# Causal attention: the next image's units are given to the steps by TensorE time and query columns instead of by count

## What was changed

Before, slot number `at * len(beside) // of` was due after step number `at` of `of`, so that each step with t >= 1 got an equal count of slots. Now progress is counted in query columns of those steps, each slot has a cost (a table for the kinds that use TensorE, 0.4 for the others), and a slot is taken when the cost spent, with half its own, is no more than the share of columns done. A second slot that uses TensorE is not taken in the same step, except in the last step of the image. The order of the slots stays.

```diff
+C_COST = {"xt": 0.49, "qkv": 1.07, "turn": 0.44, "ot": 0.48, "proj": 0.93}
+C_QUIET = 0.4
+
+
+def c_cost(slot):
+
+    return sum(C_COST[e[0]] for e in slot if e[0] in C_COST) or C_QUIET
...
     for p in range(B):
         beside = (c_finish_slots(p - 1) if p else []) + (c_embed_slots(p + 1) + c_turn_slots(p + 1) if p + 1 < B else [])
-        at, of, taken = 0, sum(len(s) - 1 for s in SPANS), 0
+        of = sum(C_WIDTHS[q] - first for q in range(BLOCKS) for first, _ in SPANS[q][1:])
+        whole, spent, at, taken = sum(map(c_cost, beside)), 0.0, 0, 0
         for q in range(BLOCKS):
             for t in range(len(SPANS[q])):
                 events.append(("scores", p, q, t))
                 if t == 1 and (p or q):
                     events.append(("sums", p * BLOCKS + q - 1))
                 if t >= 1:
-                    at += 1
-                    while taken < at * len(beside) // of:
+                    at += C_WIDTHS[q] - SPANS[q][t][0]
+                    busy = False
+                    while taken < len(beside) and (at == of or spent + c_cost(beside[taken]) / 2 <= whole * at / of):
+                        banked = any(e[0] in C_COST for e in beside[taken])
+                        if banked and busy and at < of:
+                            break
+                        busy = busy or banked
                         events += beside[taken]
+                        spent += c_cost(beside[taken])
                         taken += 1
                 events.append(("weigh", p, q, t))
```

## What the kernel has to compute

```python
h = _rmsnorm(x, ln1_w)                                    # x: (8, 3137, 64)
q = (h @ wq.T).reshape(Bx, Tx, 4, 16).transpose(0, 2, 1, 3)
k = (h @ wk.T).reshape(Bx, Tx, 2, 16).transpose(0, 2, 1, 3)   # k, v repeated for 2 heads each
v = (h @ wv.T).reshape(Bx, Tx, 2, 16).transpose(0, 2, 1, 3)
q = q * cos + _rotate_half(q) * sin
k = k * cos + _rotate_half(k) * sin
scores = jnp.einsum('bhtd,bhsd->bhts', q, k) / jnp.sqrt(jnp.float32(16))
scores = jnp.where(causal[None, None], scores, jnp.float32(-1e+30))
att = jax.nn.softmax(scores, axis=-1)
y = jnp.einsum('bhts,bhsd->bhtd', att, v).transpose(0, 2, 1, 3).reshape(Bx, Tx, Cx)
x = x + y @ wo.T
```

## Where the time went without the edit

| what | value |
|---|---|
| median of 3 runs | 14069.25 us (14062.4 to 14074.49) |
| profiled execution | 14077.95 us, span 14075.8 us |
| PE / ACT / DVE busy over the span | 88% / 81% / 46% |
| causal attention, first to last copy of its accumulator | 11055.2 to 12887.5 us |
| a middle image | about 11271 to 11502 us: PE 208.81, ACT 156.75, DVE 115.40 us busy, granted clock 0.90 |
| the last image, which has only a finish beside it | 12712 to 12888 us: PE 173.12, ACT 152.08, DVE 19.43 us busy, granted clock 1.00 |

### Profiler output for the unedited kernel

One profiled execution on the slowest core, in us unless ns is written; L12 is line 12 of the kernel. 1 busy time (PEld: TensorE's weight loads), 2 busy tenths in 40 slices (PEclk: granted clock), 3 DMA queues, 4 the chain that ended last, 5 costly groups with the idle time before them and its releaser, 6 DMA issues. The chain is left out here.

```text
span 14075.8 us, 275963 instructions
## 1 busy us (share of the span) xinstructions
PE 12332.1 (88%) x107090; PEld 3976.9 (28%) x107090; DVE 6405.0 (46%) x15436; ACT 11351.5 (81%) x14143; POOL 1511.3 (11%) x1561
## 2 busy tenths in 40 slices
PE   4579999999998999999999989998877698997999
PEld 2322222222222322222222222222111233333333
DVE  5664544445454544545454444431100544442665
ACT  0069999999999999999999999999998466665333
POOL 1110000000000000001000000000000000000554
PEclk7689999999999999999999999999999798897999
DMA  0000000000000000000000000000000000001232
GB/s 18 10 12 9 7 11 11 8 13 8 9 7 11 11 7 10 10 7 8 13 9 9 6 11 11 8 9 6 4 1 4 10 18 13 18 13 35 59 75 56
DMA packets 551536, 201.72 MB, mean 14 GB/s; under 512 B 515931, under 2 KB 525382, under 8 KB 550214
## 3 DMA queue, kind: packets, MB, share of 16 engines
q1 hardware_dynamic: 550214, 183.48, 6.2%
HBM read 123.79 MB, written 59.85 MB: 13 GB/s over the span
## 5 line engine op out<-in xcount | busy, mean ns | idle before, releaser
L1287 ACT ACTIVATE probs<-ring 128x898 f32<-128x898 f32 (+1 forms) x11200 | 9309.5, 941 | 489.8 <-PE ring L1238 440.4
L1222 PE MATMUL acc<-probs,v 128*5 128x449 f32 x44800 | 5360.5, 546 | 723.6 <-ACT probs L1287 576.4
L1238 PE MATMUL ring<-qt,kt 32*128 32x449 bf16 (+1 forms) x22400 | 2276.8, 363 | 164.8 <-ACT probs L1287 158.3
L1238 PEld LDWEIGHTS ring<-qt,kt 32*128 32x128 bf16 (+1 forms) x22400 | 645.2, 91 | 4566.8 <-ACT probs L1287 3818.7
L1917 ACT ACTIVATE ca_probs<-ca_ring 128x1024 f32<-128x1024 f32 (+4 forms) x1744 | 1267.7, 781 | 599.9 <-PE ca_ring L1862 412.7
L1222 PEld LDWEIGHTS acc<-probs,v 128*5 128x5 f32 x44800 | 727.5, 85 | 2148.7 <-issue 2081.4
L2327 ACT ACTIVATE moe_gate<-moe_ps_a 128x512 f32<-128x512 f32 (+1 forms) x672 | 368.5, 551 | 657.2 <-PE moe_ps_b L2288 653.9
L634 POOL TENSOR_TENSOR arena<-arena,hm 128x392 f32<-128x392 f32 x512 | 440.3, 890 | 3455.3 <-DVE arena L731 3455.3
L1862 PE MATMUL ca_ring<-ca_qkt 128*128 128x512 bf16 (+4 forms) x3488 | 770.7, 337 | 16.0 <-ACT ca_probs L1917 14.4
L1884 PE MATMUL ca_acc<-ca_probs,ca_v 128*17 128x512 f32 (+4 forms) x6976 | 745.2, 503 | 30.8 <-issue 30.2
L2287 PE MATMUL moe_ps_a<-moe_f,moe_w_all 64*64 64x512 f32 (+3 forms) x1792 | 657.5, 582 | 40.0 <-DVE moe_hid L2224 19.0
(11 more groups left out here) (341 smaller groups left out, 11951.0 us busy)
## 6 DMA issues: line engine op xcount, KB each, us to landing
moe_spread<-shares SPq DMA_DIRECT2D x48, 1024.0 KB
ca_x<-seq SPq DMA_DIRECT2D x16, 800.0 KB, 5.7
w_x<-tokens SPq DMA_DIRECT2D x512, 12.2 KB
tokens<-arena SPq DMA_DIRECT2D x512, 12.2 KB
w_x<-padded SPq DMA_DIRECT2D x512, 12.2 KB
padded<-arena SPq DMA_DIRECT2D x512, 12.2 KB
x<-seq SPq DMA_DIRECT2D x8, 800.0 KB, 6.3
moe_x<-x SPq DMA_DIRECT2D x8, 800.0 KB, 9.6
```

What stands on the lines that cost most here:

```text
L1222: ins = mm.matmul(acc[32 * h:32 * h + D + 1, 0:WIDTHS[qb]], v[b % 2][0:keys_of(t), t, 4 * hg + h, :], probs[0:keys_of(t), h % 2, 0:WIDTHS[ ...
L1238: ins = mm.matmul(ring[0:keys_of(t), n % RING, h % 2, 0:WIDTHS[qb]], kt[s % 2][rows, t * P:t * P + keys_of(t)], qt[s % 2][rows, qb * WIDE: ...
L1287: sc.activation(pb[n % PROBS][0:keys_of(t), :, 0:width], ring[0:keys_of(t), n % RING, :, 0:width], ACT.Exp).then_inc(exp_done, 1)
```

## Forecast, written ahead of the run

Nearly full TensorE and ScalarE were taken to bound wide blocks, turns the narrow block. Six less 2.5 gave net 3.5 to 4 us on six images, 6 to 8 on image 0: about 31 us, 14038 us, range 13995 to 14085.

## Timing with the edit

The kernel needs nearly the same time, 0.2% more.

The changed kernel took 14101.29 us (median, 14090.07 to 14115.15) against 14071.11 us (14062.4 to 14091.46): ratio 1.002, 95% interval 1.0013 to 1.0028, so 30 us slower, where 31 us faster had been forecast. Its profiled execution took 14115.15 us.

A forecast was written before the change was run, and what follows sets the result against it.

The forecast's parts named there:

- The prediction's sum: Causal attention, seven images with a next one: net 3.5 to 4 us on six, 6 to 8 on image 0, about 31 us.
- the strongest way to slower: Embedding squeezed into fewer columns: TensorE waits 1.5 us for VectorE on six groups, 9 us an image, net +35 us, 14104 us.
- The turns moved: Middle image: 18 or 19 of 26 turns stay in the narrow block, about 7 move; image 0 about 9 instead of 22.
- The narrow block: Middle image's narrow block: 42 us for 26 turns becomes 36 us with 19 turns and 6 bare steps, 6 less.
- The price of a turn in a wide step: In wide blocks a moved turn costs 0.36 us, so 7 give back 2.5 us.

## Afterwards

### Why the prediction was wrong

**The main cause.** The change speeds up the embedding of the next image, and VectorE can't follow. By TensorE time the slots for rotary and norms are cheap (0.4 each), so a group of four tiles got three steps of attention instead of four. On VectorE a group takes 9.3 us either way. TensorE, which takes its work in a fixed order, waits for the normed input of nearly every group: 63.9 us in all instead of 14.7. And a step of attention of about 2 us, that used to run in the group's shade, now stands outside it. With only this squeeze put into the kernel before, and no turn moved, it took 14111.5 us beside 14083.9, 28 us more. With the groups back at four steps and a held-back start the changed kernel took 14040.6 us beside 14083.9. These two show the main cause.

**How much of the loss it is.** That the squeeze alone cost 28 us and the whole change 30 is a coincidence, as the change also won 55.5 us in the narrow blocks. Outside them it lost 87.1 us in the traces: 76.3 in the fourth to sixth blocks, 6.1 in the first to third, 4.7 in the last image's narrow block. The squeeze alone has 41.6 us in its fourth to sixth blocks. Another 16 us are VectorE too, in another place: the copy of the third block's accumulator comes late behind the preparation of the next image, and TensorE waits 2.6 to 2.8 us for it in each middle image. 7.3 us come from the last image. Some 20 us were not taken apart; the turns moved into the sixth block are part of them.

**The step that failed.** The prediction's sum had the gain in the narrow block and the price of the moved turns, and put TensorE's wait for VectorE in the embedding at nothing. It named that wait only as the strongest way to slower: 1.5 us in each of six groups, 9 us an image, 14104 us. Measured were 49 us more of it, and 76.3 us in the fourth to sixth blocks, against the 31 us that were to be won. The six waits of image 1 were 1.85, 1.78, 1.55, 2.37, 1.77 and 0.96 us, 10.3 in all, where the kernel before already had 2.4. So as a mechanism and in size this way to slower was right, but that its 14104 us stands so near the measured 14101.3 us is partly luck. Its own terms, 9 us on seven images less the 31, make 32 us and not 35, and image 0 has only 2.3 us of these waits; it had neither the late copy nor the last image, and a smaller gain in the narrow blocks. The busy times before allowed to see it: VectorE was busy 25.1 of 30 us there, with groups four steps of 2.35 us apart, so three steps, 7 us, could not hold a group with 7.9 us of VectorE work. The budget of a step follows from the cost table by hand: a group costs 0.49 + 1.07 + 0.4 + 0.4 = 2.36. All slots of a middle image cost 54.5 and its counted steps have 36888 columns, so a full step brings 54.5 x 512 / 36888 = 0.76, which makes 3.1 steps.

**The turns moved: right.** 19 turns in a middle narrow block and 23 in the sixth were forecast, and so it came. Image 0 has 12, not about 9, as seven turns went into its fifth block, not ten.

**The narrow block: right in kind, a little low.** 6 us less an image were forecast, 41.77 to 33.65 us in image 1 were measured, 8.1 less. All seven images together gained 55.5 us.

**The price of a turn in a wide step: too high.** 0.36 us each, 2.5 us back for seven, had been reckoned. The sixth block with 23 turns took 51.8 us, and the same block beside the last image, with three to five units, 48.0 to 48.9 us. So 23 turns cost 3 to 4 us more than those units. As two units more made 0.9 us, an estimate of the block with nothing beside it is 46.7 us, and of a turn 5.1 / 23, some 0.2 us. The block became 6 us shorter, mostly because TensorE's waits at the bound's square root and flag now fall in the fifth block: 6.1 us an image in the sixth before, 5.2 us in the fifth after. With the embedding priced higher, so that most of these waits stayed in the sixth block, with 20 turns, it was as long as before to within 4 us over eight images.

**That square root** costs ScalarE two table loads. In the timeline of the changed kernel:

```profile
11410.29 1.28 ACT L1924 ACT_TABLE_LOAD   x1
...
11411.59 0.29 ACT L1924 ACTIVATE ca_bound<-ca_bound 128x100 f32<-128x100 f32 x1
11411.89 1.28 ACT L1933 ACT_TABLE_LOAD   x1
```

The change moves this by some steps and neither adds nor removes a load. The Trainium skill, "ScalarE: Activation LUTs", section "What ACT_TABLE_LOAD costs", puts the instruction at about 1283 ns; the trace agrees with 1.28 us.

**The last image: not foreseen.** 7.3 us of the 31.6 in the traces come from the last image, which was taken as even. Its narrow block has four units fewer, and the clock fell to 1.2 GHz in it: 21.2 us for 16.5. With that image's slots put back by count alone the block took 16.5 us. The fall lies in a gap of 2.49 us on TensorE, while the 800 KB load for the last finish runs, which by count starts only after the block. Whether the missing units or the load opened the gap stays open.

**The sum as it came out**, from the traces, after less before: narrow blocks of seven images -55.5, sixth blocks -27.9, fourth and fifth +104.2, first to third +6.1, last narrow block +4.7, together +31.6 us.

**A bound that could have been read.** The `tensor_tensor` operations of a group on VectorE have fixed lengths: 0.56 us for 128x384 in fp32, 0.41 to 0.43 us for 128x256. The Trainium skill, "VectorE: DVE Perf Modes", section "The TRN2 errata — SBUF-src ops pay a fixed extra latency per instruction", has (N + 151) / 0.96 ns for an fp32 `tensor_tensor` add, which it found exact at 512 and 2048 elements; an estimate from it is 557 ns for 384 and 424 ns for 256. The trace agrees (0.56 and 0.41 to 0.43 us).

### What to carry to other kernels

When side work is spread under main work, pace each kind of it by the engine that it loads most. A slot without a matmul isn't free: here two such slots held a good part of a group's 9.3 us on VectorE. With them counted at 0.4 the idea lost 30 us; at 0.9, and with the preparation slots at 0.6, it won 43 us. Before trusting a new pacing, divide the busiest side engine's time for one unit of work by the main time that it is now given. And look at the end stretch, where units that end earlier also set the next load free earlier: here TensorE got a gap of 2.49 us there, its clock fell, and the block took 4.7 us more.

### What the runs showed of the hardware

- The last narrow block ran at a granted clock of 1.00 with PE busy 15.10 and 15.11 of 16 us in two kernels, when four units stood in it. In the changed kernel PE was busy 3.20 of 5 us from 12900 us on, and the clock fell to 0.60 in the next 5 us and 0.50 after. The last microsecond before the fall has no TensorE work at all: it lies in the gap of 2.49 us, to 12906.39 us. The stretch became 4.7 us longer with less work in it. Whether the load that runs there (DMA share 0.67 and 0.86) opened the gap is not shown. The rows:

```profile
12900.00:12905.00 5.00, 3.20 (x63) 1.88 (x55) 1.78 (x7) 2.09 (x9) 0.00 (x0) 1.00 0.67 148
12905.00:12906.00 1.00, 0.00 (x0) 0.00 (x0) 0.00 (x0) 0.00 (x0) 0.00 (x0) 0.99 0.86 146
12905.00:12910.00 5.00, 3.61 (x62) 2.10 (x62) 0.00 (x0) 2.09 (x10) 0.00 (x0) 0.60 0.19 32
12910.00:12915.00 5.00, 4.55 (x82) 2.66 (x80) 0.00 (x0) 2.85 (x13) 0.00 (x0) 0.50 0.01 3
```

- The reduction over partitions on GpSimd shows as 0.37 us, but VectorE waited 6.39 us for its result:

```profile
11407.22 0.37 POOL L1534 PARTITION_ALL_REDUCE ca_k_most<-ca_k_part  x1 [13.40 <-issue]
11407.62 0.41 DVE L1626 TENSOR_SCALAR ca_bound<-ca_norm,ca_k_most 128x50 f32<-128x50 f32 x2 [6.39 <-POOL ca_k_most L1534]
```
